# An expert layer's first product with its weights stationary, and unread matmuls between short TensorE jobs

## What was changed

`up` swaps its operands: blocks of 128 columns of `w1` stand in the array, and `eT` streams through, 128 columns at a time, so that the hidden block comes out transposed. `turn_hidden`, `hs` and their semaphores go; bias and ReLU read the product directly. ScalarE copies the 2048 columns of a tile's `w1` from the register-addressed store to a fixed buffer `first`, two tiles ahead. TensorE's order in a tile is now `up(k)`, the token transposes of k+1, `down(k)`. In the arena `gat` and `first` now lie over buffers of the last chunk, with waits to match. `run_on(count)` issues 512-column bf16 matmuls into a bank that nobody reads, between the short jobs after the last chunk and ahead of the first tile.

```diff
--- before.py
+++ after.py
@@ -322,12 +322,10 @@
 
         weights, d0 = carve(0, [E, DC * F + FC * D])
         eT, d0 = carve(d0, [UNROLL, DC, P])
-        hs, d0 = carve(d0, [F])
         hT, d0 = carve(d0, [FC, P])
         yo, d0 = carve(d0, [UNROLL, 2 * D])
-        assert d0 <= gat_at
-        gat, d0 = carve(gat_at, [UNROLL, PK])
-        assert d0 <= pks_at
+        gat, d0 = carve(d0, [UNROLL, PK])
+        first, d0 = carve(d0, [UNROLL, DC * F])
 
         wqkv, _ = carve(pks_at, [3, DC, D])
 
@@ -413,8 +411,7 @@
         gat_in = [sem(f"gat_in{u}") for u in range(UNROLL)]
         et_ready, et_sb = sem("et_ready"), sem("et_sb")
         h_ready = sem("h_ready")
-        h_act, h_dve = sem("h_act"), sem("h_dve")
-        ht_ready = sem("ht_ready")
+        first_s = sem("first_s")
         ht_act, ht_dve = sem("ht_act"), sem("ht_dve")
         ye_ready = sem("ye_ready")
         alph_s = sem("alph_s")
@@ -462,6 +459,9 @@
                     body(it * UNROLL + u, u, it)
             for u in range(UNROLL):
                 body(TILES - UNROLL + u, u, TILES // UNROLL - 1)
+
+        w_cols = weights.rearrange("p e f -> p (e f)")
+        EACH = DC * F + FC * D
 
         def y_rows(j):
 
@@ -843,7 +843,7 @@
             deviations(CH - 1)
             second_norm(CH - 1)
             pool.wait_ge(aff_ready, CH)
-            pool.wait_ge(pk_s, CH - 1)
+            pool.wait_ge(pk_s, CH)
             pool.memset(gat[:, :, :], 0.0).then_inc(gat_clear, 1)
 
             def gather(k):
@@ -1029,25 +1029,32 @@
             def expert_of(k):
                 return act.value_load(tile_tab[0:1, bass.ds(k, 1)], min_val=0, max_val=E - 1)
 
-            def hidden(k):
-
+            def hidden(k, e):
                 act.wait_ge(h_ready, 2 * k + 1)
-                act.copy(hs[:, 0:HALF], ps[:, 1, :]).then_inc(h_act, 1)
+                for b in range(4):
+                    last = act.activation(hT[:, b], ps[:, 1, b * P:(b + 1) * P], ACT.Relu,
+                                          bias=tabT[:, bass.ds(e * FC + b, 1)])
+                last.then_inc(ht_act, 1)
+
+            def lay_first(k, u):
+
+                e = expert_of(k)
+                wait_apart(act, w_ready, e + 1)
+                act.copy(first[:, u], w_cols[:, bass.ds(e * EACH, DC * F)]).then_inc(first_s, 1)
 
             def tile(k, u, it):
+                left = TILES - 1 - k if isinstance(k, int) else TILES
                 e = expert_of(k)
 
                 act.wait_ge(gat_in[u], 16 * it + 16)
                 act.activation(alph[:, u, 0:1], gat[:, u, 2 * D:2 * D + 1], ACT.Exp, scale=-1.0).then_inc(alph_s, 1)
-                act.wait_ge(ht_ready, 2 * k + 1)
-                for c in range(4):
-                    last = act.activation(hT[:, c], ps[:, 3, c * P:(c + 1) * P], ACT.Relu,
-                                          bias=tabT[:, bass.ds(e * FC + c, 1)])
-                last.then_inc(ht_act, 1)
-                if not (isinstance(k, int) and k == TILES - 1):
-                    hidden(k + 1)
-
-            hidden(0)
+                hidden(k, e)
+                if left >= 2:
+                    lay_first(k + 2, (u + 2) % UNROLL)
+
+            act.wait_ge(packed_done, 1)
+            lay_first(0, 0)
+            lay_first(1, 1)
             tiles_of(act, tile)
 
 
@@ -1301,22 +1308,19 @@
                                              tabT[:, bass.ds(e * DC + (E * (FC + DC) + c), 1)], ALU.mult, ALU.add)
                 last.then_inc(et_sb, 1)
 
-            def hidden(k):
+            def hidden(k, e):
                 dve.wait_ge(h_ready, 2 * k + 2)
-                dve.tensor_copy(hs[:, HALF:], ps[:, 2, :]).then_inc(h_dve, 1)
+                for b in range(4, FC):
+                    last = dve.tensor_scalar(hT[:, b], ps[:, 2, (b - 4) * P:(b - 3) * P],
+                                             tabT[:, bass.ds(e * FC + b, 1)], 0.0, ALU.add, ALU.max)
+                last.then_inc(ht_dve, 1)
 
             def tile(k, u, it):
                 left = TILES - 1 - k if isinstance(k, int) else TILES
                 e = expert_of(k)
-                dve.wait_ge(ht_ready, 2 * k + 2)
-                for c in range(4, FC):
-                    last = dve.tensor_scalar(hT[:, c], ps[:, 4, (c - 4) * P:(c - 3) * P],
-                                             tabT[:, bass.ds(e * FC + c, 1)], 0.0, ALU.add, ALU.max)
-                last.then_inc(ht_dve, 1)
+                hidden(k, e)
                 if left >= 1:
-                    hidden(k + 1)
-                if left >= 2:
-                    scale_shift(k + 2, (u + 2) % UNROLL)
+                    scale_shift(k + 1, (u + 1) % UNROLL)
 
                 dve.wait_ge(alph_s, k + 1)
                 dve.tensor_scalar(alph[:, u, 1:2], alph[:, u, 0:1], 1.0, None, ALU.add).then_inc(y_chain, 1)
@@ -1331,8 +1335,6 @@
                                          in1=gat[:, u, D:2 * D], op0=ALU.mult, op1=ALU.add).then_inc(yo_s, 1)
 
             scale_shift(0, 0)
-            hidden(0)
-            scale_shift(1, 1)
             tiles_of(dve, tile)
 
 
@@ -1650,6 +1652,12 @@
                         if is_last:
                             turn_attention(CH - 2, 1)
 
+            def run_on(count):
+
+                for _ in range(count):
+                    pe.matmul(ps[:, 6, :], identB[:, :], onesB[:, :].unsqueeze(1).broadcast_to([P, 4, P]),
+                              start=True, stop=True)
+
             pe.wait_ge(max_s, 4 * NS)
             pe.wait_ge(tab_sb, 1)
             groups_of(group)
@@ -1659,26 +1667,37 @@
             project(CH - 2, 1)
             rank(CH - 3)
             turn_output(NG - 1, 1)
+            run_on(5)
             turn_attention(CH - 1, 0)
             turn_attention(CH - 1, 1)
+            run_on(2)
             project(CH - 1, 0)
             project(CH - 1, 1)
             turn_y(CH - 2, 0)
             turn_y(CH - 2, 1)
             affinity(CH - 2)
             turn_affinity(CH - 2)
+            run_on(6)
             turn_y(CH - 1, 0)
             turn_y(CH - 1, 1)
+            run_on(2)
             affinity(CH - 1)
             turn_affinity(CH - 1)
+            run_on(3)
             rank(CH - 2)
+            run_on(3)
             fill_list(CH - 3)
+            run_on(3)
             rank(CH - 1)
             count_rows()
+            run_on(6)
             fill_list(CH - 2)
+            run_on(3)
             last_tiles()
             number_tiles()
+            run_on(8)
             fill_list(CH - 1)
+            run_on(3)
             choose_ids()
 
             pe.wait_ge(table_s, 1)
@@ -1693,50 +1712,36 @@
                     mm = transpose(ps[:, 0, c * P:(c + 1) * P], gat[:, u, c * P:(c + 1) * P])
                 mm.then_inc(et_ready, 1)
 
-            w_cols = weights.rearrange("p e f -> p (e f)")
-            EACH = DC * F + FC * D
-
             def up(k, u):
-                e = expert_of(k)
-                wait_apart(pe, w_ready, e + 1)
+
+                pe.wait_ge(first_s, k + 1)
                 pe.wait_ge(et_sb, k + 1)
-                for half in range(2):
+                for b in range(FC):
                     for c in range(DC):
-                        mm = pe.matmul(ps[:, 1 + half, :], eT[:, u, c],
-                                       w_cols[:, bass.ds(e * EACH + (c * F + half * HALF), HALF)],
+                        mm = pe.matmul(ps[:, 1 + b // 4, b % 4 * P:(b % 4 + 1) * P],
+                                       first[:, u, c * F + b * P:c * F + (b + 1) * P], eT[:, u, c],
                                        start=(c == 0), stop=(c == DC - 1))
-                    mm.then_inc(h_ready, 1)
-
-            def turn_hidden(k):
-                for half, s in ((0, h_act), (1, h_dve)):
-                    pe.wait_ge(s, k + 1)
-                    for c in range(4):
-                        at = half * HALF + c * P
-                        mm = transpose(ps[:, 3 + half, c * P:(c + 1) * P], hs[:, at:at + P])
-                    mm.then_inc(ht_ready, 1)
-
-            def down(k, u, left, it):
-                e = expert_of(k)
+                    if b % 4 == 3:
+                        mm.then_inc(h_ready, 1)
+
+            def down(k, u, e):
                 for half, s in ((0, ht_act), (1, ht_dve)):
                     pe.wait_ge(s, k + 1)
-                    for c in range(4 * half, 4 * half + 4):
-                        mm = pe.matmul(ps[:, 5 + u, 0:D], hT[:, c], w_cols[:, bass.ds(e * EACH + (DC * F + c * D), D)],
-                                       start=(c == 0), stop=(c == FC - 1))
-                    if half == 0 and left >= 2:
-
-                        turn_tokens(k + 2, (u + 2) % UNROLL, it + 1 if u == 0 else it + 2)
+                    for b in range(4 * half, 4 * half + 4):
+                        mm = pe.matmul(ps[:, 5 + u, 0:D], hT[:, b], w_cols[:, bass.ds(e * EACH + (DC * F + b * D), D)],
+                                       start=(b == 0), stop=(b == FC - 1))
```

(12 more changed lines are left out.)

## The computation

```python
x = L0_attn_x                                   # (4, 1024, 256) float32
x = x + attention(layernorm(x))                 # 16 heads of 16, causal, ALiBi
# expert layer, E = 8, D = 256, F = 1024; x as 4096 rows
aff = x @ centroids.T
eid = argmax(aff, axis=-1)                      # one expert for each row
alpha = sigmoid(sum(x * centroids[eid], axis=-1, keepdims=True))
xn = (x - mean(x)) * rsqrt(var(x) + 1e-5)
xln = xn * ln_g[eid] + ln_b[eid]
for e in range(E):
    h = relu(xln @ w1[e] + b1[e])
    ffn = ffn + onehot[:, e:e + 1] * (h @ w2[e] + b2[e])
out = x + alpha * ffn
```

## Baseline

| what | value |
|---|---|
| time, median of 3 runs | 1017.57 us (1017.12 to 1017.71) |
| the profiled execution | 1018.83 us, span 1017.0 us |
| busy share of the span | PE 93%, PEld 49%, DVE 66%, ACT 46%, POOL 44% |
| chain that ended last | PE 81%, DVE 12%, DMA 2%, issue 2%, ACT 1%, POOL 1% |
| granted TensorE clock, mean | 0.966 |
| granted clock 655 to 660 us, and in each 5 us from 660 to 695 us | 0.82, and 0.50 |
| granted clock 710 to 1000 us | 1.00 |
| TensorE busy in 660 to 690 us | 11.8 of 30 us |
| ScalarE's copy of 128x512 float32 (`hs`), mean | 586 ns |
| ScalarE's bias and ReLU of 128x128, mean | 368 ns |

### Its profile

The page is one execution under the profiler, slowest core; times in us unless marked ns, Lnnn a source line. Parts: engine busy times, 40 slices in busy tenths (PEclk is TensorE's granted clock), DMA queues, the critical chain, the costliest instruction groups (busy, mean ns, idle before and its releaser), DMA issues.

```text
span 1017.0 us, 18208 instructions
## 1 busy us (share of the span) xinstructions
PE 946.5 (93%) x5481; PEld 503.0 (49%) x5482; DVE 674.2 (66%) x2125; ACT 469.3 (46%) x869; POOL 447.3 (44%) x755
## 2 busy tenths in 40 slices
PE   5999899999999999999999999647999999999995
PEld 3655233333433444434444434434676667776674
DVE  4667888888888888888888882373444444444442
ACT  2443167666667567566665677331222222222221
POOL 4545123333267675775675858611222222222221
PEclk9999689999999999999999999958999999999998
DMA  6784655433555437515554247738111111111100
GB/s 223 177 253 143 107 65 65 61 45 52 58 66 78 81 34 127 65 38 91 64 80 84 31 82 289 188 86 289 47 47 37 42 52 50 46 38 33 44 22 1
DMA packets 68011, 88.52 MB, mean 87 GB/s; under 512 B 9900, under 2 KB 52255, under 8 KB 67747
## 3 DMA queue, kind: packets, MB, share of 16 engines
q1 hardware_dynamic: 62948, 75.04, 36.3%
q0 software_dynamic: 4992, 12.61, 4.1%
HBM read 63.88 MB, written 26.10 MB: 88 GB/s over the span
## 4 chain that ended last, share of the span: by engine, by line
PE 81%; DVE 12%; DMA 2%; issue 2%; ACT 1%; POOL 1%; DVEq 0%; POOLq 0%; ACTq 0%; SPq 0%
PE ps L1705 13%; PE ps L1723 13%; PE ps L1469 13%; PE ps L1397 12%; PE ps L1450 10%; PE ps L1342 8%; PE ps L1409 6%; DVE ps L1091 5%; PE ps L1426 3%; DVE mx L1094 3%; PE ps L1510 2%; DMA arena<-in_L_attn_x_dram 1%; DVE st L1159 1%; DVE arena L1153 1%; DVE mx L1091 1%
## 5 line engine op out<-in xcount | busy, mean ns | idle before, releaser
L979 ACT ACTIVATE arena<-ps 128x1024 f32<-128x1024 f32 (+3 forms) x384 | 296.0, 813 | 126.9 <-PE ps L1450 125.1
L1091 DVE CUSTOM_DVE_ANT_0 ps<-ps,maskF 128x512 f32<-128x512 f32 (+3 forms) x512 | 240.7, 515 | 39.9 <-PE ps L1397 36.2
L1397 PE MATMUL ps<-arena 99*128 99x512 bf16 (+3 forms) x768 | 234.0, 340 | 19.4 <-DVE mx L1091 10.4
L1450 PE MATMUL ps<-arena 102*128 102x512 bf16 (+3 forms) x768 | 190.3, 329 | 0.9 <-DVE mx L1091 0.7
L1094 DVE TENSOR_REDUCE mx<-ps 128x1 f32<-128x512 f32 x256 | 164.5, 686 | 27.9 <-PE ps L1397 26.0
L1397 PEld LDWEIGHTS ps<-arena 99*128 99x128 bf16 x768 | 73.6, 97 | 211.6 <-DVE mx L1091 87.7
L1469 PE MATMUL ps<-arena 128*32 128x512 f32 (+3 forms) x1536 | 163.6, 498 | 0.0
L788 POOL TENSOR_SCALAR_AFFINE_SELECT arena<-arena 128x512 f32<-128x512 f32 x128 | 81.7, 638 | 151.9 <-ACT arena L979 151.0
L1723 PE MATMUL ps<-arena 128*128 x624 | 147.3, 379 | 1.0 <-ACT arena L1044 1.0
L1705 PE MATMUL ps<-arena 128*128 x312 | 142.5, 600 | 1.5 <-DVE arena L1299 1.5
L851 POOL DMA_INDIRECT arena<-packed_tokens,ids x39 | 40.3, 1033 | 230.3 <-DVE arena L1330 215.7
(11 more groups left out here) (155 smaller groups left out, 910.8 us busy)
## 6 DMA issues: line engine op xcount, KB each, us to landing
arena<-qk_parts SPq DMA_DIRECT2D x192, 128.0 KB
arena<-in_L_ffn_w_dram SPq DMA_DIRECT2D x16, 1024.0 KB, 11.6
qk_parts<-arena SPq DMA_DIRECT2D x32, 384.0 KB, 2.5
packed_tokens<-arena SPq DMA_DIRECT2D x8, 1026.0 KB, 8.9
arena<-in_L_attn_x_dram SPq DMA_DIRECT2D x16, 512.0 KB, 5.3
arena<-mrows SPq DMA_DIRECT2D x96, 4.0 KB, 1.8
b2r<-in_L_ffn_b_dram SPq DMA_DIRECT2D x1, 1024.0 KB
arena<-packed_tokens,ids POOLq DMA_INDIRECT x39, 3.4
```

The costliest lines, as they stand in the source:

```text
L979: act.activation(probs[s % 3][:, 2 * p:2 * p + 2, c:], ps[:, 2 * p:2 * p + 2, c:], ACT.Exp).then_inc(exp_s, 1)
L1091: dve.tensor_tensor_reduce(src, src, maskF[:, HALF - w:], 1.0, LOW, ALU.add, ALU.max, dst).then_inc(max_s, 1)
L1397: pe.matmul(ps[:, score_bank(n, s, h), 0:chunk_cols(s)], q_aug[u][0:KS, t // 4, h, (t % 4) * P:(t % 4 + 1) * P], k_aug[u][0:KS, h, c * HAL ...
L1450: mm = pe.matmul(ps[:, h, c:], k_aug[u][0:KE, h, kt * P:(kt + 1) * P], q_aug[u][0:KE, half, h, c:], start=True, stop=not (s in DIAG and st ...
```

## Expected

TensorE was taken to bound the stretch from 692 us on. Savings of 32 (tiles) + 2.2 + 1 + 1 (clock and chain) + 1.5 (last tile), about 38 us, gave 979.5 us, range 973 to 988.

## Timing with the edit

Run time went down by 3.0%.

The changed kernel takes 987.47 us (median of 4 runs, 985.21 to 988.38) against 1017.35 us; the ratio is 0.9703, with a 95% interval of 0.9685 to 0.9721. The profiled execution is the 985.21 us one; its span is 983.5 us against 1017.0.

A forecast was written before the change was run, and what follows sets the result against it.

The forecast's parts named there:

- The tiles' term: Over 39 tiles: each drops from about 7.98 to 7.16 us, 0.82 us less, together 32 us.
- the last tile's: At the kernel's end: the last tile loses its exposed transposes and ReLUs, about 1.5 us.
- the pace of the loads: In each tile's first product: 109 ns a pass with its load, so 32 passes take 3.48 us against 3.44.
- the clock's terms: Around the first tile: unread matmuls lift the clock, giving 2.2 us, about 1 us and 1 us.
- That the weight loads hide behind the passes: In the first product: each of 32 passes has its own 128x128 load; whether these hide decides the outcome.
- The prediction's price for that case: If loads can't overlap: full 0.19 us each, first product 6.1 us, a tile gains 1.8 us, kernel about 1080 us; slower 0.05.
- the lists before: In the dependent chain before the tiles: unread matmuls save and delay by about as much; counted as 1 us.
- the second tile's share: After the first tile's first product: part of about 1 us that the lifted clock saves in transposes and second tile.
- the first product's term: In the first tile: its first product took 5.65 us at clock 0.50; the lifted clock saves 2.2 us.
- ScalarE's copy and the ReLUs stay off the path: In each tile: copy 2.3 us, ScalarE under 4 us of 7.2 with bias-and-ReLU work; ReLUs run under the products.

## Looking back

### Why the prediction's direction was right and its sum 8 us too large

The prediction was 979.5 us, 973 to 988, with 0.93 for faster; measured are 987.47 us, inside the range by 0.5 us at its upper end. A gain of 38 us was summed up, and 30 came. The tiles' term and the last tile's make nearly all of it; the pace of the loads was mis-sized, and the clock's terms are missing from the median.

**The main cause of the outcome is the removal of the transposes of the hidden block.** With the swap alone, and no unread matmul, the kernel took 988.23 us, a ratio of 0.9705 (0.9689 to 0.9721) beside 0.9703 (0.9685 to 0.9721) for the whole change. With the unread matmuls alone it took 1018.57 us against 1018.55, a ratio of 0.9997 (0.9988 to 1.0007). TensorE is the limit in the 39 tiles; each lost 0.87 us of transposes and gave 0.13 back in the first product, so a tile fell from 7.98 to 7.25 us: 39 x 0.73 = 28.5 us. The last tile's transposes and ReLUs, on which TensorE waited with nothing else to do, were about 1.3 us more: from the end of the last tile but one's second product to the end of the last's it was 5.59 us, of which transposes and product at their usual length are 0.87 + 3.46.

**That the weight loads hide behind the passes was right.** This was the step on which the direction hung. 32 passes with a 128x128 load each take 3.57 us, 112 ns a pass; a load that could not overlap would have made a tile longer. The prediction's price for that case, about 1080 us, was itself too low: it counted 32 loads of 0.19 us alone, and with the passes behind them (0.11 us each) the product would have taken 9.6 us instead of 6.1. The Trainium skill's page "TensorE: Matmul & The Clock Gate", section "Step-by-step: what each phase is for", says that the next block's weights load while the current matmul runs; this trace agrees, with 112 ns for a pass and its load together.

**Their pace was set too low: 109 ns, read from transposes.** It is 112, so the term of the tiles is 28.5 instead of 32 us. The transposes were a poor stand-in, since their loads are shorter. The trace of the kernel before has 141 ns on average for them and 190 for the first product's own (L1705), from 710 to 950 us:

```profile
L1705 PEld LDWEIGHTS ps<-arena 128*128 128x128 f32 x241 | 43.4, 190 | 43.3 <-issue 43.3
L1342 PEld LDWEIGHTS ps<-identF,arena 128*128 128x128 f32 x300 | 36.5, 141 | 6.3 <-DMA arena<-packed_tokens,ids 0.3
```

The limit in the new product is the load, not the streamed columns. With only 64 of the 128 columns streamed in each pass, the passes still started 112 ns apart, and the 32 took 3.52 us. With weight blocks of 64 columns and all columns streamed they started 109 ns apart. The old 8 passes of 512 columns stream the same columns in 3.44 us, or 107.5 ns for each 128. So load and pass are nearly equal, and the load is the longer by about 3 ns. The same skill page, in the section "LDWEIGHTS (loading the stationary operand)", gives a load's time in ns as its columns divided by 1.2, an estimate of 107 ns for 128 columns. The traces come near it: after an idle time two loads of 128 columns started 0.11 us apart, two of 64 columns 0.05.

**The terms of the clock did not arrive in the median.** The prediction counted 2.2 us from the first tile's first product, 1 us from the transposes and the second tile and 1 us in the lists before: 4.2 us. By the ratios of the swap with and without the unread matmuls they bring 0.02%, which is within the measurement. Three steps failed.

First, in the lists, saved and lost time cancel. Eight unread matmuls at the low clock lay on the chain for 3.53 us, and the last list's first matmul came 26.6 us after the last chunk's rows instead of 24.7. What was saved behind it, mostly by the higher clock, made up for that: the first product started 35.5 us after the rows against 35.3. In the five traces with unread matmuls between the earlier jobs this time is 34.9 to 35.8 us, in the three without them 35.3 to 35.5.

Second, the forecast took it that the clock, lifted by the time the first tile's rows are gathered, stays up under the first product. It did not always: the product took 3.81 us at full clock in the profiled execution of the changed kernel, but 5.41 us in the trace of the unread matmuls alone, and 5.55 us in that of the kernel with half the streamed columns, whose work up to that product is the changed kernel's. In both, the fourteen unread matmuls ahead of the first tile ran at full clock, ended by about 687.1 us and left TensorE idle for 2 us until the rows were there; the granted clock fell to 0.50 under the product, 1.0 and 1.7 us after its start. In the trace with half the streamed columns the first tile was 3.2 us longer for it (10.73 us to the second tile's start, against 7.49). The idle time alone does not decide: in the trace with the narrower weight blocks, with the same work ahead of the product, TensorE idled for 2.04 us, and the clock stayed at 1.00.

Third, the second tile's share was not the clock's. In the kernel before, it took 5.49 us from the end of the first tile's first product to the end of the second's, where the same pieces take 0.22 + 0.87 + 3.44 us later on; but the clock was already back at 1.00 from 695.7 us, before that stretch began. The new order brings this microsecond without any unread matmul: in the swap alone the pieces behind the first product have their usual length.

Where the clock does hold, the first product's term is real. With the swap and only the fourteen unread matmuls ahead of the first tile, the first product took 3.81 us instead of 5.96, and the kernel 985.31 us (984.05 to 986.06) instead of the 988.23 (986.87 to 988.41) without any: 2.9 us. There the fourteen ran at 0.50 and so lasted 5.66 us, past the end of the gather.

**ScalarE's copy and the ReLUs stay off the path,** as forecast. The copy took 1.9 us where 2.3 was estimated, and TensorE was busy without a gap from 710 to 960 us.

**What is left open.** The profiled execution of the changed kernel took 985.21 us, the other three 986.84 to 988.38; a fallen clock in the first tile is of that size, but no trace of a slower execution of that very kernel shows it. With twenty-two unread matmuls instead of fourteen the kernel took 985.72 us, with the fourteen alone 985.31; their intervals (0.9658 to 0.9693 and 0.9656 to 0.9689) overlap that of the whole change, and the runs with twenty-two lie as far apart as those of the kernel before. So it is not shown that the calls between the earlier jobs cost anything, nor why the clock fell in two traces and held in two others after about the same wait.

### What to carry to other kernels

When a product's result has to be transposed for the next one, let the weights stand and the activations stream: it comes out transposed. Here 32 weight loads in place of 8 cost 0.13 us a tile and spared 0.87 us of transposes, because a load (112 ns from start to start) was hardly longer than the pass that it hid behind (109). Read that pace from loads of the same kind, not from a neighbouring kind of pass: the transposes gave 109 ns, and their loads were shorter. Place unread matmuls at a wait that TensorE sits through anyway, and let them last to its end: those that ended 2 us early kept the clock in two traces and lost it in two, and those that ended late stood on the path for up to 1.8 us.

### What the runs showed of the hardware that was not expected

The clock can fall after the wait is over, when TensorE is already busy again. The trace of the kernel with half the streamed columns shows it (window, its length, PE busy and instructions, granted clock, DMA share, GB/s):

```profile
688.00:689.00 1.00, 0.00 (x0) 1.00 0.70 197
689.00:690.00 1.00, 0.44 (x2) 1.00 0.68 213
690.00:691.00 1.00, 0.34 (x3) 1.00 0.68 172
691.00:692.00 1.00, 1.00 (x11) 1.00 0.22 86
692.00:693.00 1.00, 1.00 (x8) 0.66 0.00 0
693.00:694.00 1.00, 1.00 (x7) 0.50 0.89 119
```

TensorE was idle for most of 687 to 691 us at a clock of 1.00, and lost the clock after 692, between one and two microseconds into full work. In the changed kernel's trace an idle stretch from 687.7 to 689.6 left it at 1.00, and so did one from 689.05 to 691.09 in the trace with weight blocks of 64 columns.

With weight blocks of 64 columns between blocks of 128, the first load after each change of width started after 0.17 to 0.33 us of idle time, and a tile became 0.22 us longer (7.47 against 7.25 us), although each load was shorter.
